# Two more experts' weights in on-chip rooms, and weight loads gated on 40 scatter issues

**Profile.** How to read it: one execution, slowest core, us unless ns; L and a number is a source line. 1 busy time by engine, 2 the same in 40 slices (tenths; PEclk the granted TensorE clock), 3 DMA queues, 4 the chain that set the end, 5 groups by cost and what they waited for, 6 DMA issues and landing times. The chain is left out here.

```text
span 612.2 us, 14047 instructions
## 1 busy us (share of the span) xinstructions
PE 539.1 (88%) x4854; PEld 484.7 (79%) x4854; DVE 350.2 (57%) x1229; ACT 297.9 (49%) x745; POOL 358.6 (59%) x474
## 2 busy tenths in 40 slices
PE   8789999999999999985005999999999999999991
PEld 7688888888888888863004999999999999999980
DVE  4476489999999999998994222222222222222220
ACT  0357767776777777761011444434344343443440
POOL 4468666666666666642213777756676666666532
PEclk9899999999999999996556999999999999999996
DMA  7994001100020002001912288989798999998941
GB/s 232 358 363 142 18 19 61 44 24 18 22 88 22 19 19 90 16 25 39 345 58 60 66 224 228 275 248 257 213 276 246 256 266 253 249 258 243 251 97 23
DMA packets 80972, 91.99 MB, mean 150 GB/s; under 512 B 8933, under 2 KB 54406, under 8 KB 80902
## 3 DMA queue, kind: packets, MB, share of 16 engines
q1 hardware_dynamic: 68511, 77.27, 38.3%
q0 software_dynamic: 10944, 12.64, 12.7%
q10 hardware_dynamic: 1447, 1.18, 0.8%
HBM read 75.21 MB, written 15.86 MB: 149 GB/s over the span
## 5 line engine op out<-in xcount | busy, mean ns | idle before, releaser
L1067 ACT ACTIVATE probT<-score_ps,b1T 128x128 f32<-128x128 f32 x384 | 109.5, 368 | 159.2 <-PE score_ps L1325 159.2
L1325 PE MATMUL score_ps<-xT,w 128*128 128x128 f32 x1024 | 131.0, 281 | 0.5 <-DVE xT L935 0.5
L1325 PEld LDWEIGHTS score_ps<-xT,w 128*128 128x128 f32 x1024 | 125.9, 197 | 0.7 <-DVE xT L935 0.7
L530 POOL DMA_INDIRECT out_dram<-x,meta x48 | 77.7, 1618 | 67.5 <-DMA out_dram<-x,meta 44.1
L944 DVE TENSOR_SCALAR o_sb<-bank,b2T 128x128 f32<-128x128 f32 x96 | 29.3, 346 | 111.7 <-PE bank L1338 109.2
L452 POOL TENSOR_TENSOR prob<-top,prob 128x1232 f32<-128x1232 f32 x32 | 72.0, 2249 | 32.5 <-DVE top L689 32.4
L1200 PE MATMUL score_ps<-proj,probT 124*128 124x34 f32 (+2 forms) x640 | 76.8, 269 | 0.1
L1200 PEld LDWEIGHTS score_ps<-proj,probT 124*128 124x128 f32 (+1 forms) x640 | 76.2, 192 | 0.3 <-ACT probT L998 0.3
L954 DVE TENSOR_SCALAR x<-bank,meta 128x256 f32<-128x256 f32 x48 | 23.2, 484 | 81.7 <-PE bank L1349 71.0
L509 POOL DMA_INDIRECT meta<-table,slot_of x48 | 45.6, 949 | 14.6 <-issue 14.3
L689 DVE TENSOR_REDUCE top<-prob 128x16 f32<-128x1232 f32 x32 | 45.6, 1424 | 10.1 <-ACT prob L1005 10.0
(11 more groups left out here) (192 smaller groups left out, 960.6 us busy)
## 6 DMA issues: line engine op xcount, KB each, us to landing
w<-in_L_ffn_W_dram SPq DMA_DIRECT2D x160, 256.0 KB, 4.9
xall<-in_L_ffn_W_dram SPq DMA_DIRECT2D x60, 256.0 KB, 4.8
proj<-in_L_ffn_W_dram SPq DMA_DIRECT2D x20, 256.0 KB, 4.5
normed<-x SPq DMA_DIRECT2D x32, 128.0 KB, 1.7
out_dram<-xall SPq DMA_DIRECT2D x8, 512.0 KB, 3.6
xall<-in_x_dram SPq DMA_DIRECT2D x6, 512.0 KB, 9.3
xall<-in_x_dram SPq DMA_DIRECT2D x4, 256.0 KB, 8.9
table<-prob ACTq DMA_DIRECT2D x2, 384.0 KB, 4.8
```

Of the source, the lines that this page charges most:

```text
L530: pool.indirect_dma_start(out_rows, bass.IndirectOffsetOnAxis(ap=meta[:, e, 0:1].bitcast(U32), axis=0), yo[:, e % 2, :], None, compute_op= ...
L1067: act.activation(hT[:, e % 2, m, :], h_psum[e % 2][:, m, :], ACT.Gelu, bias=b1T[:].rearrange("p n c -> p (n c)")[:, NM * e + m:NM * e + m + 1]
L1325: mm = pe.matmul(h_psum[e % 2][:, m, :], w1[e % W][:, sl, k, c::2], xgT[:, e % 2, k, :], start=(k == 0), stop=(k == KC - 1))
```

**Starting point.**

| what | value |
|---|---|
| median of 3 runs | 616.63 us (613.93 to 625.72) |
| profiled execution's own time | 613.97 us |
| its span | 612.2 us |
| TensorE (PE) busy | 539.1 us, 88% |
| VectorE (DVE), ScalarE, GpSimd (POOL) busy | 350.2, 297.9, 358.6 us |
| DMA, mean over the span | 91.99 MB, 150 GB/s |
| first matmul of an expert, end of the last matmul | 336.43 us, 599.79 us |
| first load of expert 12's weights issued | 349.31 us |
| last load of weights issued | 581.83 us |

**Reference program.**

```python
# x: (4, 1024, 256), 16 heads, context of 77 keys; E, S, D, M = 48, 4, 256, 256
x = x + tanh(g_xattn[0]) * attention(layernorm(x), ctx, ctx, mask, Wq, Wk, Wv, Wo)
# experts, on xf = layernorm(x).reshape(-1, D), cap = int(1.5 * 4096 / 48) = 128
logits = xf @ Wr.T
vals, idx = top_k(logits.T, cap)              # each expert takes its 128 best tokens
w = softmax(vals, axis=-1)
xg = xf[idx]
h = gelu(einsum('ecd,esdm->ecsm', xg, W1) + b1[:, None])
y = einsum('ecsm,esmk->ecsk', h, W2) + b2[:, None]
y = y.reshape(E, cap, D) * w[..., None]
out = zeros_like(xf).at[idx.reshape(-1)].add(y.reshape(-1, D))
x = x + tanh(g_ffn[0]) * out
```

**Patch.** Two further rooms are made for weights: the first in `keyroom`, where the keys lie in the first stage and scratch lists of the merge after it; the second with W1 in `prob`, the probabilities and later the table that is stored, and W2 in `keyroom`. W is 14. These rooms are loaded for experts 12 and 13 after three waits of SyncE: the exponentials are done, the table is stored, and TensorE has turned the first expert's tokens. `ISSUES`, by which `behind` spreads the other loads over the scatters, goes from 43 to 40.

```diff
-W = 12
+W = 14
...
-ISSUES = 43
+ISSUES = 40
...
-        for i in range(W - KEPT):
+        for i in range(OVER_X + 1):
...
+        spare, probs = keyroom[:], prob[:].rearrange("p a f -> p (a f)")
+        for room1, room2 in ((spare[:, 0:W1S], spare[:, W1S:W1S + W2S]),
+                             (probs[:, 0:W1S], spare[:, W1S + W2S:W1S + 2 * W2S])):
+            w1.append(room1.rearrange("p (s c m) -> p s c m", s=S, c=KC))
+            w2.append(room2.rearrange("p (s c k) -> p s c k", s=S, c=2))
...
             sp.wait_ge(s["lg_ps"], NT)
-            for e in range(KEPT + OVER_X, W):
-                load_w1(e)
-                load_w2(e)
+            load_w1(KEPT + OVER_X)
+            load_w2(KEPT + OVER_X)
...
+            sp.wait_ge(s["exp_done"], 3)
+            sp.wait_ge(s["table_stored"], 32)
+            sp.wait_ge(s["xg_ps"], 1)
+            for e in range(KEPT + OVER_X + 1, W):
+                load_w1(e)
+                load_w2(e)
             for e in range(W, E):
```

More of the change, by code:

```diff
@@ L244, in build @@
             w2.append(room[:, W1S:].rearrange("p (s c k) -> p s c k", s=S, c=2))
+        spare, probs = keyroom[:], prob[:].rearrange("p a f -> p (a f)")
[3 more added lines that the diff above has]
+            w2.append(room2.rearrange("p (s c k) -> p s c k", s=S, c=2))
+        assert len(w1) == W
         b2T = sb("b2T", [P, S // 2, E])
```

**Estimate beforehand.** TensorE was taken to set the pace in the experts' stage. Span 612.2 - 1.6 + 0.4 = 611.0 us, about 612.8 as timed beside the profiled 613.97; timed runs lie higher (median 616.63), so 614.0 us, range 611.5 to 617.5.

**Effect.** Run time went up by 1.1%.

The changed kernel took 623.56 us (median of 4 runs, 621.01 to 628.01) against 615.39 us for the kernel before (median of 4, 613.93 to 625.72): ratio 1.0114, 95% interval 1.0057 to 1.0171. Timed again later it took 620.71 us against 617.79, ratio 1.0042 (1.0012 to 1.0073). It is slower both times; how much is known only to about half a per cent. Ratios and intervals use only executions not in the slower state that some executions fall into, so a ratio need not be the quotient of the two medians beside it. The profiled execution took 621.01 us, its span is 619.2 us, 7.0 more than before.

What follows compares the result with a forecast made beforehand.

Steps and rivals of the forecast that it cites:

- so the lag melts before the end: Experts' stage: last weights go out after 40 scatters, not 43; scatters free of weights take 4.45 us, less than TensorE's 5.45.
- The 6.55 us: Late scatter-adds: time from one scatter to the next with weights still in flight, 578.73 to 585.28 us.
- The forecast gain at the end: Chain of scatter-adds ending the kernel: the last scatter starts 1.6 to 1.7 us earlier; 1.6 of 612.2 us gained.
- near 567: Experts' stage: the time at which the last weights were to go out, instead of 582 us.
- The cost at the start: Start of experts' stage: two early loads meet the first gathers, delaying the second expert's tokens; 0.4 us lost.
- a loaded gather: First gathers of the experts' stage: median 5.1 us on loaded queues, against 2.7 us on quiet ones.
- The sum: Whole kernel's span: 612.2 less 1.6 at the end plus 0.4 at the start, 611.0 us.
- the five rows of TensorE's expert: Experts' stage: TensorE's time per expert, 1.89 + 1.02 + 0.45 + 1.89 + 0.22 and small gaps, given as 5.45 us.
- weights that lie ready further ahead: Experts' stage: TensorE never waits for a weight, so weights ready two experts further ahead take nothing off its path.

**Why the prediction was wrong.**

The prediction said 614.0 us, within 611.5 to 617.5: the last scatter 1.6 us earlier, 0.4 us lost at the start, and so a gain. The kernel took 623.56 us (ratio 1.0114), and 620.71 us when timed again (1.0042): a loss.

Two words are used below. The *lag* is the time from an expert's first bias row on VectorE to the start of its scatter on GpSimd. The *pace* is the number of experts whose weights are loaded per scatter while loads go on.

**The main cause is the gate of 40 scatters.** With ISSUES put back to 43 and everything else of the change kept, early loads too, the kernel took 616.0 us, ratio 0.9992 (0.9950 to 1.0034). With 40 in the old kernel of 12 rooms and nothing else changed it took 620.01 us, ratio 1.0041 (0.9998 to 1.0085); counted from the first expert's tokens its profile was 4.9 us longer. The interval with 43 lies wholly below that of the changed kernel's first timing (1.0057 to 1.0171); it overlaps that of the second (1.0012 to 1.0073), and those two were timed on different chips, each against the kernel before.

**The step that failed is "so the lag melts before the end".** I counted the scatters that run free of weights once the loads are over, eight in place of five, and left out what the others pay. The loads are released by the scatters themselves, and ending them three scatters earlier gives each of the first 40 more to run beside: the rooms alone would have eased 36 experts' loads over 43 scatters (0.837) to 34 over 43 (0.791); the gate takes it back to 34 over 40 (0.850). Scatters 9 to 41 of the profiled runs then follow each other after 5.34 us at 0.791, 5.44 at 0.837 (before), 5.48 and 5.61 at 0.850 (the two profiles of the changed kernel), and 5.69 at 0.900; the mean time from a scatter's start to its landing grows alike: 4.49, 4.65, 4.68 and 4.81, and 4.85 us. TensorE's expert takes 5.45 us. Below that the scatters catch up; above it they fall behind until the two buffers for weighed rows are full. From then on VectorE waits for scatters, and TensorE, once it has used up what it is ahead, for VectorE's bias rows. The changed kernel lies on that line: VectorE waited for scatters 54.0 us in its first profile, in which TensorE lost nothing by it after the first eight experts, and 128.5 us in its second, in which it lost 2.7 us. Neither the kernel before nor the one with 43 has such a wait.

The 6.55 us from one scatter to the next that the prediction took as the rate beside loads were one pair; the mean of the kernel before was 5.44 us, right at TensorE's 5.45, so a slightly denser pace was enough to tip it.

**The forecast gain at the end turned into a loss.** From the last expert's bias to the last scatter the kernel before needed 5.1 us. I forecast about 3.5. It was 6.7 and 8.6 in the two profiles with 40, and 3.1 with 43 and the two rooms. So 2.0 us were there to be had at the end, without the tighter gate; with 1.3 us lost at the start and 0.5 us behind the last scatter they brought nothing (0.9992). The last weights also went out at 574.38 us, not near 567.

**The cost at the start was forecast too small and in the wrong place.** I gave 0.4 us for the early loads beside the first gathers, as a wait of TensorE for the second expert's tokens. Those tokens were turned 2.9 us after the first, as before. What came late was the experts' places and weights (`meta`), without which VectorE cannot weigh: one gather took 8.37 us, where I had 5.1 for a loaded gather, VectorE stood for `meta` 4.2, 6.9 and 6.6 us, and the next bias rows came late for TensorE. The first scatter came 14.1 us after the copy of the first expert's tokens, not 11.6. TensorE lost 3.3 us in the first profile, 1.5 in the second, and 1.3 with 43. That time does not come back; only where the pace lets the lag shrink does the end make up for it. Ten extra early loads in the old kernel, at 0.837, cost 1.0% (624.24 us, 1.0012 to 1.0191); the same early loads at 0.791 cost nothing on balance. Holding them back until the first scatter is issued did not help either (623.87 us, ratio 1.0102): TensorE lost 2.3 us then.

**Two slips of working.** The sum gave 1.2 us off, which from the median of 616.63 is about 615.4; the 614.0 took off 2.6, and no working says why. And the five rows of TensorE's expert add up to 5.47 us, not 5.45; nothing hangs on that.

**What was right:** TensorE never waits for a weight in this stage, in any of these profiles, so weights that lie ready further ahead bring nothing by themselves. **What belongs to neither kernel:** 1.65 us of the 7.0 in the profiled pair, which go with a lower granted clock in the first 60 us.

**What stays open:** how the loss divides between the early loads and the pace at exactly 0.850, since no run had that pace without a bundle of loads near the start; why 0.5 us more pass behind the last scatter with 14 rooms; and the size of the whole within 0.4 to 1.1%. The parts of a microsecond above rest on one profile of each kernel.

**What to carry to other kernels.**

Where loads are released by the progress of another stream, moving their end forward raises the load per step for every step before it. Work out the load per step, and compare the resulting period of that stream with the period of the engine that sets the pace: here a few per cent decided whether the lag melted or grew. A mean over many steps tells the period, a single pair does not. Look in the list of waits for the engine that fills the stream's buffers: when it begins to wait, the slack against a burst is gone, even where the engine that sets the pace loses nothing yet. The two extra rooms thinned out the traffic and shortened the end by 2.0 us, but the loads that filled them cost about as much at the start; they brought no time either way.

**What the runs showed of the hardware.**

The indirect DMAs of GpSimd slow down beside weight loads by more than their median tells. In the kernel before, the last loads went out at 581.83 us, and the scatters from 585.28 us on landed after 3.69 to 3.78 us (chain of waits: 3.75, 3.72, 3.69, 3.78); of those at 556.53, 567.85, 574.05 and 578.73 us, while weights were still being loaded, one took 3.90 us and the others 5.38, 5.40 and 5.75. So not every scatter took longer beside the loads; how many did differs with the pace. Two lines of the changed kernel: the nine gathers of `meta` between 345 and 372 us, then the scatters between 460 and 560 us.

```profile
DMA to landing us min/median/max: 2.2/5.2/8.4
DMA to landing us min/median/max: 3.8/4.3/6.5
```

The Trainium skill, page "DMA: Bandwidth & Descriptors", section "Queues, rings and completion order", says that each DMA engine takes turns between the queues that have work, one packet at a time. The trace agrees in that scatters and gathers go on landing during the loads, only later; no run here shows the turns themselves.

The granted clock of the first 60 us differs from run to run of the same instructions: from 15 to 60 us it was 0.89 and then 1.00 in one profile of the changed kernel and 0.97 and then 0.90 in the other, and the experts' stage began at 336.27 and 337.60 us. Over the eight profiles it began between 335.95 and 340.75 us, 4.8 us apart, and the clock goes with it: by the granted clock of the two stretches, 15 x (1 - clock) + 30 x (1 - clock) is 1.65 us in the earliest and 6.75 us in the latest (0.77 and then 0.89). That is as much as the effect looked for, so the stage is measured here from its own first row.
